# Reordering the prologue of the feature attention in a fused multi-stage kernel

**Profiler page.** The page is one execution under the profiler, slowest core; times in us unless marked ns, Lnnn a source line. Parts: engine busy times, 40 slices in busy tenths (PEclk is TensorE's granted clock), DMA queues, the critical chain, the costliest instruction groups (busy, mean ns, idle before and its releaser), DMA issues.

```text
span 740.6 us, 13495 instructions
## 1 busy us (share of the span) xinstructions
PE 678.6 (92%) x4413; PEld 525.2 (71%) x4413; DVE 492.4 (66%) x1176; ACT 404.4 (55%) x837; POOL 126.2 (17%) x199
## 2 busy tenths in 40 slices
PE   5899999899989969999898887888999999999996
PEld 2687777778768755785576554555888888888896
DVE  4766677576566656556655674575487787778886
ACT  2556465645546544115111465366577878778775
POOL 5102302300210221212322721620100000000000
PEclk9899999989979998899999999899799999999999
DMA  4000200200070000000000000000061212211110
GB/s 135 28 1 7 79 0 4 71 11 4 15 208 1 1 1 0 2 2 1 1 2 9 1 1 2 0 0 0 14 148 53 62 42 58 57 57 35 30 33 9
DMA packets 25590, 21.89 MB, mean 30 GB/s; under 512 B 3766, under 2 KB 19516, under 8 KB 25551
## 3 DMA queue, kind: packets, MB, share of 16 engines
q1 hardware_dynamic: 24895, 21.08, 10.3%
q10 hardware_dynamic: 528, 0.15, 0.1%
q0 software_dynamic: 128, 0.16, 0.1%
HBM read 19.94 MB, written 1.28 MB: 29 GB/s over the span
## 4 chain that ended last, share of the span: by engine, by line
PE 75%; DVE 10%; issue 6%; DVEq 3%; ACT 3%; POOL 1%; POOLq 1%; DMA 0%; ACTq 0%; SPq 0%
PE ps L1133 14%; PE ps L1142 13%; PE ps L644 8%; PE ps L693 5%; PE ps L905 3%; PE ps L747 3%; PE ps L922 3%; PE ps L1034 3%; PE ps L900 2%; PE ps L944 2%; PE ps L1065 2%; PE ps L724 2%; PE ps L888 2%; PE ps L1079 2%; PE ps L776 1%
## 5 line engine op out<-in xcount | busy, mean ns | idle before, releaser
L1878 ACT ACTIVATE hid<-ps,vcol_f 128x512 f32<-128x512 f32 (+1 forms) x160 | 107.2, 675 | 43.0 <-PE ps L1133 42.9
L1629 DVE TENSOR_TENSOR hid_l<-hid,hid_h 128x512 fp32r<-128x512 f32 (+1 forms) x160 | 103.2, 648 | 35.5 <-ACT hid_h L1880 32.2
L1880 ACT ACTIVATE hid_h<-ps,vcol_f 128x512 fp32r<-128x512 f32 (+1 forms) x120 | 80.6, 672 | 0.0
L1681 ACT ACTIVATE prob<-ps,nmax 128x512 f32<-128x512 f32 x64 | 44.0, 687 | 52.5 <-DVE nmax L1193 50.2
L693 PE MATMUL ps<-v_tok,probT 128*128 128x128 f32 x512 | 71.4, 285 | 0.7 <-DVE seq L1208 0.4
L693 PEld LDWEIGHTS ps<-v_tok,probT 128*128 128x128 f32 x512 | 65.8, 200 | 3.0 <-issue 2.9
L1133 PE MATMUL ps<-y_h,w_h 128*128 (+2 forms) x160 | 61.3, 383 | 0.0
L1133 PE MATMUL ps<-y_l,w_h 128*128 (+2 forms) x160 | 61.1, 382 | 0.0
L1133 PE MATMUL ps<-y_h,w_l 128*128 (+2 forms) x160 | 60.8, 380 | 0.0
L1142 PE MATMUL ps<-hid_h,w_l 128*128 128x512 f32 (+1 forms) x160 | 59.7, 373 | 0.0
L1142 PE MATMUL ps<-hid_l,w_h 128*128 128x512 f32 (+1 forms) x160 | 59.6, 372 | 0.0
(11 more groups left out here) (283 smaller groups left out, 1417.3 us busy)
## 6 DMA issues: line engine op xcount, KB each, us to landing
gate_b<-gimg_d SPq DMA_DIRECT2D x32, 256.0 KB, 3.3
w<-in_L_txt_W SPq DMA_DIRECT2D x8, 256.0 KB, 2.8
w_raw<-in_L_ffn_W SPq DMA_DIRECT2D x8, 256.0 KB, 3.8
w_e<-in_L_ffn_W SPq DMA_DIRECT2D x8, 256.0 KB, 4.5
gate_b<-gtxt_d SPq DMA_DIRECT2D x8, 154.0 KB, 3.0
x_in<-in_x SPq DMA_DIRECT2D x4, 256.0 KB, 3.9
out<-seq SPq DMA_DIRECT2D x4, 256.0 KB
w_k<-in_L_txt_Wk SPq DMA_DIRECT2D x4, 64.0 KB, 1.9
```

What stands on the lines that cost most here:

```text
L1629: dve.tensor_tensor(hid_l[:, e % 2, f, 0:width], hid[:, n % 4, 0:width], hid_h[:, e % 2, f, 0:width].bitcast(F32), ALU.subtract).then_inc( ...
L1681: act.activation(prob[:, n % 2, :], ps[:, n % 2, :], ACT.Exp, bias=nmax[:, n:n + 1], accum_out=psum_e[:, n:n + 1]).then_inc(S["prob_ready" ...
L1878: op = act.activation(hid[:, n % 4, 0:width], ps[:, n % 4, 0:width], ACT.Gelu_apprx_tanh, bias=bias)
L1880: op = act.activation(hid_h[:, e % 2, f, 0:width], ps[:, n % 4, 0:width], ACT.Gelu_apprx_tanh, bias=bias)
```

**Starting point.**

| | before |
|---|---|
| median of 3 runs | 742.45 us (742.09 to 744.12) |
| profiled execution: time / span | 742.39 us / 740.6 us |
| mean granted TensorE clock | 0.951 of full speed |
| busy: PE / DVE / ACT / POOL | 92% / 66% / 55% / 17% of the span |

**Task.**

```python
def _L0_ffn_ref(x, ...):                     # x: (4, 589, 128)
    hx = _layernorm(x, ln_g, ln_b)
    q = (hx @ Wq).reshape(b, n, h, dh).transpose(0, 2, 1, 3)     # h = 2, dh = 64
    k = (hx @ Wk).reshape(b, n, h, dh).transpose(0, 2, 1, 3)
    v = (hx @ Wv).reshape(b, n, h, dh).transpose(0, 2, 1, 3)
    q = _l2norm(q) * scale * qn_g            # x / sqrt(sum(x^2) + 1e-12)
    k = _l2norm(k) * scale * kn_g
    scores = einsum('bhqd,bhkd->bhqk', q, k) * dh ** (-0.5)      # causal
    attn = softmax(scores)
    y = einsum('bhqk,bhkd->bhqd', attn, v).transpose(...).reshape(b, n, d) @ Wo
    gate = softmax(y @ gate_W + gate_b)
    hid = gelu(einsum('bnd,edf->bnef', y, W1) + b1)
    return einsum('bned,bne->bnd', einsum('bnef,efd->bned', hid, W2) + b2, gate)
```

**Change tried.** On TensorE, the keys and values of both samples are projected ahead of the queries of both. The query lengths of both samples go into columns of one bank (bank 7, which held keys and values of the second sample) and not into each sample's own query bank; TensorE therefore waits for all key/value copies before them, and for both length additions before it transposes the second sample's keys into that bank. ScalarE squares the queries as soon as they are projected, and VectorE scales them after the squares (before, the squares came after the scaling). VectorE's order becomes: key lengths of both samples, first sample's keys and queries, query lengths of both, second sample's keys and queries.

```diff
+        BANK_SSQ, COL_SSQ = 7, 2 * P
...
 (TensorE)
                         pe.matmul(ps[:, 4 * s + 2 + i % 2, 0:2 * D], sT[:, s, i * P:(i + 1) * P], w_fqkv[:, D:3 * D],
                                   start=True, stop=True).then_inc(S["fa_kv"], 1)
+                for s in range(2):
                     wide(4 * s, w_fqkv[:, 0:D], sT[:, s, :], TP).then_inc(S["fa_q"], 1)
+                pe.wait_ge(S["fa_kv_sb"], nth(p, 2 * TILES, 2 * TILES))
                 for s in range(2):
                     pe.wait_ge(S["fa_sqT"], nth(p, 2, s + 1))
                     for i in range(TILES):
-                        mm = pe.matmul(ps[:, 4 * s + 1, 2 * P + FH * i:2 * P + FH * (i + 1)], sqT[:, s, i * P:(i + 1) * P], hhalf[:, :],
+                        c0 = COL_SSQ + FH * (s * TILES + i)
+                        mm = pe.matmul(ps[:, BANK_SSQ, c0:c0 + FH], sqT[:, s, i * P:(i + 1) * P], hhalf[:, :],
                                        start=True, stop=True)
                     mm.then_inc(S["fa_ssq"], 1)
                 for s in range(2):
                     pe.wait_ge(S["fa_norm"], nth(p, 2, s + 1))
+                    if s == 1:
+                        pe.wait_ge(S["fa_ssq_sb"], nth(p, 2, 2))
...
 (VectorE)
                 def head_queries(s):
-                    dve.wait_ge(S["fa_q"], nth(p, 2, s + 1))
+                    dve.wait_ge(S["fa_sqT"], nth(p, 2, s + 1))
...
-                for s in range(2):
-                    lengths(s)
-                    head_queries(s)
-                for s in range(2):
+                def normalise_keys(s):
                     dve.wait_ge(S["fa_rs"], nth(p, 2, s + 1))
...
-                for s in range(2):
-                    dve.wait_ge(S["fa_ssq"], nth(p, 2, s + 1))
-                    dve.tensor_scalar(ssq[:, s, :, :], ps[:, 4 * s + 1, 2 * P:2 * P + FH * TILES].rearrange("p (t h) -> p t h", h=FH),
+
+                lengths(0)
+                lengths(1)
+                normalise_keys(0)
+                head_queries(0)
+                for s in range(2):
+                    dve.wait_ge(S["fa_ssq"], nth(p, 2, 2))
+                    c0 = COL_SSQ + s * FH * TILES
+                    dve.tensor_scalar(ssq[:, s, :, :], ps[:, BANK_SSQ, c0:c0 + FH * TILES].rearrange("p (t h) -> p t h", h=FH),
                                       1e-12, None, ALU.add).then_inc(S["fa_ssq_sb"], 1)
+                normalise_keys(1)
+                head_queries(1)
...
 (ScalarE)
-                    act.wait_ge(S["fa_qT"], nth(p, 2 * FH, FH * (s + 1)))
+                    act.wait_ge(S["fa_q"], nth(p, 2, s + 1))
                     act.activation(sqT[:, s, :], banks(4 * s, TP), ACT.Square).then_inc(S["fa_sqT"], 1)
```

**Forecast.** No engine was full; a chain of small steps through ScalarE, VectorE, TensorE and GpSimd bounded both prologues. Gains of 2.4 us (second) and 1.4 us (first), 3.8 of 742.45, gave 738.6 us, range 736.6 to 741.2.

**Outcome.** Faster: a run takes 0.56% less time than it did.

| | before | after |
|---|---|---|
| median of 12 runs each | 743.03 us (739.60 to 744.12) | 738.56 us (736.55 to 740.92) |
| ratio, 95% interval | | 0.9944 (0.9929 to 0.9960) |
| span of the profiled execution | 740.6 us | 736.4 us |
| mean granted TensorE clock | 0.951 | 0.951 |

The kernel became 0.56% faster, about 4.2 us by the ratio (3.0 to 5.3 us by its interval).

A forecast was written before the change was run, and what follows sets the result against it.

The forecast's parts named there:

- Keys and values first: Second prologue: first sequence's query product moved behind both key/value products brings second sequence's last key copy about 1.1 us forward.
- Squares ahead of the scaling: Second prologue: squares straight from the query bank, second squares about 2.1 us sooner, length products ending near 473.0 or 474.0.
- The piece behind the length products: Second prologue: additions, second keys' normalisation, half the key transposes take about 2.4 us, then first scores some 2.1 us.
- The first prologue: First feature-attention prologue: length products already take the short 1.28 us, so a gain of 1.4 us was expected.
- Each shift should pass whole into the softmax loop: Behind each prologue: gains of 2.4 us (second) and 1.4 us (first) carry undiminished into the following softmax loop.
- The sum: Whole kernel: gains of both prologues add to 3.8 us of 742.45.
- The way to a slower kernel: Prologues: length products at 2.29 us per sequence, second keys and queries behind them, later first scores; 743.6 us, slower 0.05.

**Why the prediction was right.**

**The main cause.** The changed prologue reaches its first row maximum 6.0 us earlier in the two traces, summed over both turns (17.87 and 18.12 us before, 14.99 and 15.00 us after), because waits went from it and because TensorE's clock stayed up behind them in the first turn. For the waits, two chains had to become shorter together. One leads from the second sequence's keys over GpSimd's power (their reciprocal lengths) to their normalisation; the other from its queries over ScalarE's squares and the length products (TensorE's sums of the squares) to the same place in VectorE's order. In the changed kernel they arrive together: in the second prologue GpSimd's power ends at 469.86 us and the length additions at 469.93 us. With the query products put back among the keys and values, the first chain is 1.1 us longer and the prologues take 17.5 and 16.5 us; with the squares put back behind the scaling, the second is longer and they take 18.3 us each. Both kernels measured 1.0043 times the time before, so neither part makes the kernel faster without the other. That VectorE takes the key lengths of both sequences ahead of the queries, and that the query lengths share a bank, was not put back by itself; what these parts are worth is not shown.

**Keys and values first: right.** It was predicted to bring the second sequence's last key copy about 1.1 us forward. That copy started 7.88 us into the second prologue before and 6.79 us after.

**Squares ahead of the scaling: right.** The second squares were expected 2.1 us sooner, and the length products of the second prologue 11.1 to 12.1 us into it. The squares started 2.05 us sooner and the products ended at 11.09 us (14.05 before).

**The piece behind the length products: too long.** For the second prologue, additions, normalisation, half of the transposes and the first scores were put at some 4.5 us; they took 3.9, as the first scores took 1.5 and not 2.1 us.

**The first prologue: mis-sized, by the clock.** It was to gain 1.4 us, as its length products already ran at the short duration; it gained 2.88. The products ended 1.93 us sooner into it, as the sum has it; the term that failed is the work behind them, which the sum makes half a microsecond longer than before and which took 2.83 instead of 3.78 us. Before, TensorE idled 1.6 us between the length products of the two sequences, and the key transposes and first scores behind them ran at a granted clock of 0.56; after, without the gap, at 1.00. Two extra products whose results nobody reads, put into that gap of the kernel before with every wait left in place, took its prologues to 16.65 and 15.58 us in the profiled execution, at 1.00 from the first length products on. Against these the first prologue after is 1.66 us shorter at the same clock. The second, 15.00 us with its last 3.9 us at 0.57, would be near 13.9 us at 1.00 (an estimate: transposes and scores at the first prologue's 0.72 and 0.90 us, not 1.24 and 1.47), also 1.7 us shorter. So of 6.0 us some 3.3 are removed waiting, and 2.7 are clock, by this estimate and in these traces. The Trainium skill (TensorE: Matmul & The Clock Gate, Part 1) has the same two levels and says that activity releases the throttle; the traces agree on the levels, with 0.50 and 1.00, and in the first prologue on the activity. The second prologue after does not show it: TensorE was busy through all 2.34 us around its length products and for 3.79 of the 3.91 us behind them, and those ran at 0.57. Why the clock fell there is open.

**"Each shift should pass whole into the softmax loop": wrong.** The loops took 0.65 us more in sum, and in the stretch with the output products behind the second loop the clock was 0.78 and not 1.00, so that it took 7.85 instead of 6.21 us from the last row maximum to the gate products. From the first scaled tokens to the end the changed execution was 3.6 us ahead, not 6.0; another 0.6 us came from the stages ahead. The loops' share is mostly GpSimd's splitting of the experts' weights, which holds up VectorE's small operations beside it (0.16 us became up to 1.18): with the splitting moved behind both turns, all loops of three kernels took 32.8 to 33.1 us, where they had taken 33.5 to 35.7, and the changed kernel's were 0.28 us longer in sum than those of the kernel before, not 0.65. It also explains most of why the kernel with only the query order put back was slower than before with prologues 2.0 us shorter: its loops took 35.71 and 34.88 us, 3.25 us more than before; its stretch to the gate products took 1.7 us more as well. The Trainium skill (SBUF — State Buffer, Who interferes with whom) calls the ports that GpSimd and VectorE share an exclusive lock; the trace agrees, in that a one-column product took 1.24 us and ended within 0.01 us of GpSimd's subtraction.

**The sum.** 3.8 us were forecast and 4.2 measured (3.0 to 5.3). The time was right by luck, through errors against each other: in the two traces, a prologue gain forecast too small by 2.2 us, a loss of 2.4 us behind it that the forecast did not have, and 0.6 us from stages that the change does not touch. The way to a slower kernel, length products of 2.29 us for each sequence, did not occur: both together took 2.18 us in either turn.

**Open.** The clock's share of the median is not settled. Filling the gap gave 3.8 us of prologue in the profiled execution, but the median did not move (0.9997, 0.9973 to 1.0021): five of its 12 executions took 744.6 to 744.8 us at mean granted clocks of 0.947 to 0.950, where the profiled one took 740.59 us at 0.955. The second prologue of the kernel before took 18.12 us in one trace and 16.57 in another kernel whose instructions up to there are the same but for GpSimd's. The 3.3 us of removed waits alone lie within the measured interval. The gain is not clock alone: at the same mean granted clock the changed kernel was the shorter one, with 738.1 us in two executions against 740.7 to 742.3 in ten of the kernel before at 0.951, and 736.6 to 739.1 in five against 739.6 to 739.8 in four at 0.953.

**What to carry to other kernels.**

Where two chains meet at one wait, look for the one that arrives second once the first is shortened: here the kernel became no faster with either part of the change left out, and together they took 6 us out of the prologues. Read the clock of the stretch before pricing a chain by its rows: with nothing done but fill a gap of 1.6 us on TensorE, the two prologues took 16.65 and 15.58 us in one trace instead of 17.87 and 18.12. One such trace is no gain yet, as the median did not follow it. And look at what the background engine does in the stage behind a shift: work of GpSimd that nothing in the softmax loop waits for cost each loop 0.7 to 2.7 us, by where it fell.

**What the runs showed of the hardware.**

TensorE's clock fell in different stretches of kernels that differ little. The stretch between the loops took 7.85 to 9.14 us, and that from the last row maximum to the gate products 6.21 or 6.22 us in three of eight traces and 7.58 to 7.89 in the others, in the changed kernel 7.85 us as it is and 6.22 us with GpSimd's splitting moved; the granted clock was 1.00 in the three and 0.77 or 0.78 in the five. A difference of one microsecond behind such a stretch is no evidence on a change until the clock beside it has been read.
